# Adaptive layer norm, causal attention and a gated expert layer on one core: the maxima turned at once and one tick position later, products of 512 columns, and the causal mask of the row scores on VectorE

## The chip, the cores and the metric

The kernel runs on one core of a Trainium2 chip. The core has a matrix engine (TensorE), three engines for other work (VectorE, ScalarE, GpSimd) and SyncE, which here issues the transfers. The metric is the device time of one execution in microseconds; lower is better. A time is the median of several executions. The profile is of one more execution, and its rows are times of that one.

## The reference

Four sequences of 512 tokens with 128 features go through a block. The layer norm is scaled and shifted per sequence by values made from a small conditioning input. Then comes causal attention with 16 heads of 8 features, whose result is scaled by a gate and added to the input; a second layer norm; and a mixture of 4 experts, each one a whole encoder layer (attention with 16 heads without a mask, layer norm, a 128-512-128 feed-forward with relu, layer norm). A gate picks 2 experts for each sequence, so the kernel computes 4 causal attentions and 8 expert layers.

```
scores = einsum('bhqd,bhkd->bhqk', q, k) / sqrt(8)
scores = where(causal, scores, -inf)            # the first attention only
att    = einsum('bhqk,bhkd->bhqd', softmax(scores), v)
x      = x + ga * (att @ Wmix + bmix)
h      = layernorm(x) * (1 + cb) + sb
x      = x + gb * sum over 2 experts of weight * encoder_layer(h)
```

## The kernel before

**Units and bodies.** The 12 attentions are units 0 to 11: units 0 to 3 are the causal ones (kind "A"), 4 to 11 the expert layers (kind "B"). The program is a sequence of bodies, one per unit and a few more at either end. A body has 16 ticks, a tick four slots (0 to 3). Body u runs the softmax and the value products of unit u, four ticks for each of four groups of four heads. It also holds the later steps of unit u-1 (output projection, layer norms, feed-forward) and the earlier steps of units u+1 and u+2 (layer norm, q, k, v, and row scores). These steps are named items. The lists ATTN_ITEMS, LATE_ITEMS, EARLY_ITEMS and POST_ITEMS (lines 72 to 103) give each a tick and a slot; an item comes right behind its slot. Every engine walks the same list (walk, line 145) and issues its own part, so the lists set the order on each engine, and semaphores set the rest. Items with the same tick and slot go in the order early, late, attention, post. A name that ends in "-" is the first half of an item on TensorE; only its last half sets a semaphore.

**Two kinds of scores.** Exact maxima of the rows are wanted for the softmax, while the exponentials are made with the keys on the partitions. So the scores are computed twice. The row scores S (score_tile, line 846) have 128 queries on the partitions and up to 512 keys in a row: one product of bf16 parts (72 rows deep), for kind A followed by a second product, id_b times mask_q, which adds -1e30 above the diagonal of the last 128 columns. VectorE takes each tile's row maximum (line 1091). Four ticks later the key scores T (key_scores, line 865) are computed with the negated maxima as three more rows of depth, ScalarE takes their exponential (line 736), and TensorE multiplies with v (P, line 905). In a tick TensorE's order is T0; T1 S0 S1 T2 P; S2; T3 S3 (TENSOR_ORDER). For kind A a tile of tick t of its group has (t+1) x 128 keys in S and 512 - 128 t queries in T.

**From the maxima to the key scores.** When a group's 16 tiles are reduced, item mx on VectorE (split_max, line 1094) splits the 16 negated maxima of each partition into three bf16 parts with four small instructions. Item off on TensorE (turn_off, line 910) turns them from partitions to rows: four transposes of 12 columns (3 parts x 4 heads), one for each tile of queries. ScalarE copies the 12 x 512 result out of PSUM (copy_off, line 752), and SyncE's load_off (line 471) copies it into three rows of qstk, where the first T0 of the group reads it. The item mx stands in slot 3 of a group's last tick, off in slot 3 of the tick behind it.

**The shared banks.** S tiles and the results of the items share four PSUM banks in turn. The n-th user waits until the user four places before it has been read (wait_for_bank, line 836): VectorE's maximum for an S tile, ScalarE's or VectorE's copy for an item. Three more banks hold T, one the value products.

**Products with features on the partitions.** q, k and the four parts of the first feed-forward product are computed as two halves of 256 columns into one bank (to_features and in_bank), one behind the other with no wait between them.

Of the kernel before, what the change touches and what calls it, by code (L numbers as in the profile page):

```python
# [31 lines left out]
P = 128  # L32
NB, S, D = 4, 512, 128
HD = 8
T = S // P
# [21 lines left out]
def kind(u):  # L57
# [15 lines left out]
    (0, 0, "stk3"), (0, 3, "off1"), (1, 0, "vp3"), (3, 3, "mx2"), (4, 3, "off2"), (7, 3, "mx3"), (8, 3, "off3"),  # L73
# [3 lines left out]
    (12, 1, "stk2"), (12, 3, "off0"), (13, 0, "vp2"), (15, 3, "mx1"),  # L77
# [3 lines left out]
        (0, 1, "loadA"), (2, 2, "ln1a"), (3, 1, "nm1"), (8, 0, "hT-"), (8, 0, "hT"), (9, 1, "q-"), (9, 1, "q"),  # L81
        (10, 2, "k-"), (10, 2, "k"), (11, 2, "q2"), (12, 2, "scrq"), (12, 2, "k2"), (13, 2, "scrk"),
    ],
    "B": [
        (2, 0, "loadB"), (6, 0, "q-"), (6, 0, "q"), (7, 0, "k-"), (7, 0, "k"), (8, 2, "q2"), (9, 2, "k2"),
# [21 lines left out]
ONE_PIECE = ("gate", "off0", "off1", "off2", "off3", "out0", "out1", "out2", "out3")  # L107
# [93 lines left out]
def adaln_kernel(nc, x, w_attn, cols_attn, row_attn, w_exp, rows_exp, gate_wT, gate_b, cT, wmod, out):  # L201
    ctx = ExitStack()
    with ctx:
# [101 lines left out]
        mask_q = sb("mask_q", [P, P], BF16)  # L305
# [283 lines left out]
        def _(pool):  # L589
# [10 lines left out]
            chain.link(nc.gpsimd.tensor_copy(mask_q[:, :], neg[:, :]))  # L600
# [118 lines left out]
        def _(act):  # L719
# [98 lines left out]
        def _(pe):  # L818
# [27 lines left out]
            def score_tile(b, tick, c):  # L846
# [6 lines left out]
                if t == 0 and c == 0:  # L853
# [393 lines left out]
```

## Time and profile before

| what | value |
|---|---|
| median of 3 runs | 794.21 us (792.59 to 795.14) |
| profiled execution | 797.59 us |
| its span, first to last instruction | 795.5 us |
| mean granted TensorE clock | 0.951 of 2.4 GHz |
| TensorE busy | 709.3 us, 89% |
| VectorE busy | 576.7 us, 72% |
| ScalarE busy | 491.5 us, 62% |
| GpSimd busy | 258.0 us, 32% |

The causal bodies lie between about 64 and 278 us and the expert bodies between 278 and 750 us; before and behind them the pipeline fills and drains. "Busy" is the time in which at least one instruction of an engine runs. Weight loads of TensorE (PEld) overlap its products (PE). A product's duration holds its way through the array, so products behind one another start at shorter distances than they last. The chain of waits is followed back from the last instruction to what released each step. Waits are idle times of an engine before an instruction, with the instruction that released it.

### The profile page before, as it was taken

Reading aid. Unit: us, or ns where it says so; the run is one execution under the profiler, and the core shown is the slowest. Engines: PE = TensorE matmul, PEld = TensorE weight load, DVE = VectorE, ACT = ScalarE, POOL = GpSimd, SP = SyncE. Lnnn points to the kernel's source line nnn. Section 1 sums busy time; section 2 is a strip of 40 time slices with the busy share of each in tenths; the row PEclk is TensorE's granted clock in tenths of the full one; section 3 lists DMA queues with packets and bytes.
Section 4 is the critical chain, followed back from the end, with each engine's and each line's share of the span. In section 5 each row is a group of like instructions: output and inputs, shape, how many; then the busy total and the mean of one; then the engine's idle time right before and its main releaser. Section 6 shows DMA issues by size and latency. Waiting matters only on the chain.

```text
span 795.5 us, 13359 instructions
## 1 busy us (share of the span) xinstructions
PE 709.3 (89%) x4680; PEld 334.2 (42%) x4680; DVE 576.7 (72%) x1352; ACT 491.5 (62%) x994; POOL 258.0 (32%) x470
## 2 busy tenths in 40 slices
PE   5489998998989989989989999999998999999943
PEld 3245554554543332344335344344433533533422
DVE  3377677776879889887986986887887798697111
ACT  3136666666565766776776676667677667667711
POOL 4212234233150160052352332415415233134263
PEclk9669999998999999999999999999999999999977
DMA  3752432716316425523414414324152332140000
GB/s 87 193 155 62 151 98 61 238 39 213 85 46 185 108 68 153 151 64 117 122 42 150 122 46 147 95 71 148 33 164 63 117 84 59 31 124 2 31 20 13
DMA packets 80042, 78.77 MB, mean 99 GB/s; under 512 B 4260, under 2 KB 76644, under 8 KB 79976
## 3 DMA queue, kind: packets, MB, share of 16 engines
q1 hardware_dynamic: 79976, 77.93, 34.0%
q8 instruction: 37, 0.61, 0.3%
q14 instruction: 29, 0.24, 0.1%
HBM read 44.81 MB, written 32.52 MB: 97 GB/s over the span
## 4 chain that ended last, share of the span: by engine, by line
PE 71%; DVE 19%; POOL 3%; DMA 2%; ACT 2%; issue 2%; SPq 1%; POOLq 0%; DVEq 0%; ACTq 0%
PE pv_ps L905 18%; PE shared L859 17%; PE st_ps L879 16%; DVE row_max L1091 8%; PE shared L947 6%; PE shared L959 4%; PE shared L952 3%; PE shared L916 2%; DVE stats L1038 2%; PE shared L941 2%; PE shared L862 1%; DVE max_parts L1102 1%; PE st_ps L882 1%; DVE max_parts L1104 1%; DMA k_scratch<-k_parts 1%
## 5 line engine op out<-in xcount | busy, mean ns | idle before, releaser
L1091 DVE TENSOR_REDUCE row_max<-shared 128x1 f32<-128x512 f32 (+3 forms) x768 | 435.3, 616 | 111.9 <-PE shared L859 57.5
L736 ACT ACTIVATE probs<-st_ps 128x512 f32<-128x512 f32 (+3 forms) x768 | 376.2, 542 | 164.5 <-PE st_ps L879 103.3
L859 PE MATMUL shared<-kstk,qstk 72*128 72x512 bf16 (+3 forms) x768 | 255.9, 366 | 17.8 <-DVE row_max L1091 13.4
L879 PE MATMUL st_ps<-qstk,kstk 75*128 75x512 bf16 (+3 forms) x768 | 259.3, 361 | 8.3 <-ACT probs L736 8.3
L905 PE MATMUL pv_ps<-probs,vpad 128*32 128x512 f32 (+3 forms) x1536 | 187.4, 560 | 0.7 <-ACT probs L736 0.7
L859 PEld LDWEIGHTS shared<-kstk,qstk 72*128 72x128 bf16 x768 | 76.9, 100 | 189.9 <-DVE row_max L1091 95.0
L879 PEld LDWEIGHTS st_ps<-qstk,kstk 75*128 75x128 bf16 x768 | 75.0, 100 | 70.3 <-ACT probs L736 13.4
L638 POOL COPY vpad<-v_sb 128x128 f32<-128x128 f32 x48 | 13.8, 290 | 160.5 <-PE pv_ps L905 160.5
L905 PEld LDWEIGHTS pv_ps<-probs,vpad 128*32 128x32 f32 x1536 | 30.4, 108 | 66.1 <-ACT probs L736 32.7
L862 PE MATMUL shared<-mask_q,id_b 128*128 128x128 bf16 x256 | 57.4, 234 | 0.0
L655 POOL TENSOR_TENSOR q_r<-q_f,q_parts 128x512 f32<-128x512 f32 x11 | 12.8, 1159 | 134.6 <-ACT q_parts L779 134.6
L882 PE MATMUL st_ps<-mask_k,id_b 128*128 128x128 bf16 x256 | 56.0, 225 | 0.0
L947 PE MATMUL shared<-x_T,w_post 128*128 128x256 f32 x128 | 39.5, 443 | 0.9 <-ACT x_T L806 0.9
L617 POOL TENSOR_SCALAR var_e<-mv 128x4 f32<-128x4 f32 x24 | 5.4, 226 | 102.4 <-DVE mv L1041 101.7
L811 ACT ACTIVATE hid<-shared,w_post 128x512 f32<-128x512 f32 x32 | 22.1, 690 | 26.0 <-PE shared L947 25.9
L916 PE MATMUL shared<-id_b,max_parts 128*12 128x128 bf16 x192 | 19.7, 228 | 19.8 <-DVE row_max L1091 18.4
L1201 DVE TENSOR_TENSOR t<-shared,x 128x128 f32<-128x128 f32 x32 | 9.2, 287 | 35.7 <-PE shared L959 35.7
L959 PEld LDWEIGHTS shared<-w_post,hid 128*128 128x128 f32 x256 | 33.1, 192 | 4.5 <-issue 1.7
L755 ACT ACTIVATE off_rows<-shared 12x512 bf16<-12x512 bf16 x48 | 27.9, 581 | 11.1 <-PE shared L916 10.6
L959 PE MATMUL shared<-w_post,hid 128*128 128x128 f32 x256 | 33.6, 276 | 0.8 <-ACT hid L811 0.8
L947 PEld LDWEIGHTS shared<-x_T,w_post 128*128 128x128 f32 x128 | 28.1, 224 | 8.3 <-issue 1.3
L679 POOL TENSOR_TENSOR x_pre<-h_post,rows_post 128x512 f32<-128x512 f32 x8 | 10.1, 1267 | 55.0 <-DMA x_post<-out_x 36.6
(142 smaller groups left out, 686.4 us busy)
## 6 DMA issues: line engine op xcount, KB each, us to landing
qstk<-q_scratch SPq DMA_DIRECT2D x48, 288.0 KB
kstk<-k_scratch SPq DMA_DIRECT2D x48, 288.0 KB
q_scratch<-q_parts SPq DMA_DIRECT2D x33, 384.0 KB, 3.9
k_scratch<-k_parts SPq DMA_DIRECT2D x33, 384.0 KB, 4.4
w_post<-in_w_exp SPq DMA_DIRECT2D x8, 579.5 KB, 4.9
rows_post<-in_rows_exp SPq DMA_DIRECT2D x8, 384.0 KB, 4.7
w_in<-in_w_exp SPq DMA_DIRECT2D x8, 193.0 KB, 2.6
q_scratch<-q_parts SPq DMA_DIRECT2D x6, 192.0 KB, 4.3
```

The costliest lines, as they stand in the source:

```text
L736: nc.scalar.activation(probs[:, tick % PBUF, slot, lo:S], st_ps[:, (NJ * tick + slot) % RING, lo:S], ACT.Exp, scale=SCALE).then_inc(exp_do ...
L755: nc.scalar.activation(off_rows[:, g % 2, :], bank(b, name).bitcast(BF16)[0:PARTS * NJ, 0:S], ACT.Copy)\
L859: ins = nc.tensor.matmul(dst[:, 0:keys], qstk[0:KROWS, h, t * P:(t + 1) * P], kstk[0:KROWS, h, 0:keys], start=True, stop=(knd == "B"))
L862: ins = nc.tensor.matmul(dst[:, t * P:keys], id_b[:, :], mask_q[:, :], start=False, stop=True)
L879: ins = nc.tensor.matmul(st_ps[:, i % RING, lo:S], kstk[0:KALL, h, key * P:(key + 1) * P], qstk[0:KALL, h, lo:S], start=True, stop=(b.step ...
L882: ins = nc.tensor.matmul(st_ps[:, i % RING, lo:lo + P], id_b[:, :], mask_k[:, :], start=False, stop=True)
L905: ins = nc.tensor.matmul(pv_ps[32 * j:32 * j + 32, lo:S], vpad[:, key, g, j, :], probs[:, s % PBUF, j, lo:S], start=(key == 0 and g % 2 == 0),
L916: ins = nc.tensor.transpose(dst[0:PARTS * NJ, t * P:(t + 1) * P], max_parts[:, g % 2, t, :, :].rearrange("p i j -> p (i j)"), id_b[:, :])
L947: return nc.tensor.matmul(dst, w, src[:, t * S // 2:(t + 1) * S // 2], start=True, stop=True)
L952: return lambda t, dst: nc.tensor.matmul(dst, src[:, t * P:(t + 1) * P], w, start=True, stop=True)
L959: ins = nc.tensor.matmul(bank(b, name)[:, 0:D], hid[:, c, t * P:(t + 1) * P], w_post[:, i:i + D], start=(c == 0), stop=(c == FC - 1))
L1091: v.tensor_reduce(row_max[:, g % 2, t, c:c + 1], shared[:, use.bank(("S", n)), 0:keys], AX.X, ALU.max)\
```

## The change

- **Mask.** The second product of a kind-A row-score tile is left out. VectorE's reduction of such a tile becomes one tensor_tensor_reduce: it adds a 128 x 512 fp32 mask (zeros, then the triangle, shifted so that the triangle meets the last 128 keys), multiplies by -1, writes the tile as bf16 to one of four buffers ("masked") and takes the minimum into neg_max. It waits on max_done for the tile four before it. Kind B keeps tensor_reduce, now negated.
- **One turn.** The maxima lie as (head, tile), the parts as (part, head, tile): 48 columns side by side, turned by one transpose. ScalarE copies 48 x 128, SyncE's transfer moves 48 rows of 128. The four splitting instructions become copy, subtract, copy, subtract.
- **Place.** off moves from slot 3 of a tick to slot 0 of the next one: off0 (12,3) to (13,0), off1 (0,3) to (1,0), off2 (4,3) to (5,0), off3 (8,3) to (9,0).
- **Products.** q, k and ff0 to ff3 are one product of 512 columns each.

```diff
-    (0, 0, "stk3"), (0, 3, "off1"), (1, 0, "vp3"), (3, 3, "mx2"), (4, 3, "off2"), (7, 3, "mx3"), (8, 3, "off3"),
+    (0, 0, "stk3"), (1, 0, "off1"), (1, 0, "vp3"), (3, 3, "mx2"), (5, 0, "off2"), (7, 3, "mx3"), (9, 0, "off3"),
...
-    (12, 1, "stk2"), (12, 3, "off0"), (13, 0, "vp2"), (15, 3, "mx1"),
+    (12, 1, "stk2"), (13, 0, "off0"), (13, 0, "vp2"), (15, 3, "mx1"),
...
-ONE_PIECE = ("gate", "off0", "off1", "off2", "off3", "out0", "out1", "out2", "out3")
+ONE_PIECE = ("off0", "off1", "off2", "off3", "q", "k", "ff0", "ff1", "ff2", "ff3", "out0", "out1", "out2", "out3", "gate")
...
-        row_max = sb("row_max", [P, 2, T, NJ])
-        max_r = sb("max_r", [P, 2, T, NJ])
-        max_parts = sb("max_parts", [P, 2, T, PARTS, NJ], BF16)
-        off_rows = sb("off_rows", [PARTS * NJ, 2, S], BF16)
+        neg_max = sb("neg_max", [P, 2, NJ, T])
+        max_r = sb("max_r", [P, 2, NJ, T])
+        max_parts = sb("max_parts", [P, 2, PARTS, NJ, T], BF16)
+        off_rows = sb("off_rows", [PARTS * NJ * T, 2, P], BF16)
...
-        mask_q = sb("mask_q", [P, P], BF16)
+        mask_q = sb("mask_q", [P, S])
+        masked = sb("masked", [P, BANKS, S], BF16)
...
-            chain.link(nc.gpsimd.tensor_copy(mask_q[:, :], neg[:, :]))
+            nc.gpsimd.memset(mask_q[:, 0:S - P], 0.0)
+            chain.link(nc.gpsimd.tensor_copy(mask_q[:, S - P:S], neg[:, :]))
...
-                nc.scalar.activation(off_rows[:, g % 2, :], bank(b, name).bitcast(BF16)[0:PARTS * NJ, 0:S], ACT.Copy)\
+                nc.scalar.activation(off_rows[:, g % 2, :], bank(b, name).bitcast(BF16)[0:PARTS * NJ * T, 0:P], ACT.Copy)\
...
-                ins = nc.tensor.matmul(dst[:, 0:keys], qstk[0:KROWS, h, t * P:(t + 1) * P], kstk[0:KROWS, h, 0:keys],
-                                       start=True, stop=(knd == "B"))
-                if knd == "A":
-                    ins = nc.tensor.matmul(dst[:, t * P:keys], id_b[:, :], mask_q[:, :], start=False, stop=True)
-                ins.then_inc(s_full, 1)
+                nc.tensor.matmul(dst[:, 0:keys], qstk[0:KROWS, h, t * P:(t + 1) * P], kstk[0:KROWS, h, 0:keys],
+                                 start=True, stop=True).then_inc(s_full, 1)
...
-                for t in range(T):
-                    ins = nc.tensor.transpose(dst[0:PARTS * NJ, t * P:(t + 1) * P],
-                                              max_parts[:, g % 2, t, :, :].rearrange("p i j -> p (i j)"), id_b[:, :])
-                ins.then_inc(misc_full, 1)
+                nc.tensor.transpose(bank(b, name).bitcast(BF16)[0:PARTS * NJ * T, 0:P],
+                                    max_parts[:, g % 2, :, :, :].rearrange("p i j t -> p (i j t)"), id_b[:, :])\
+                  .then_inc(misc_full, 1)
...
-            def to_features(w, src):
-
-                def piece(t, dst):
-                    return nc.tensor.matmul(dst, w, src[:, t * S // 2:(t + 1) * S // 2], start=True, stop=True)
-                return piece
+            def to_features(b, name, w, src):
+
+                wait_for_bank((b.u, name))
+                nc.tensor.matmul(bank(b, name), w, src, start=True, stop=True).then_inc(misc_full, 1)
...
-                v.tensor_reduce(row_max[:, g % 2, t, c:c + 1], shared[:, use.bank(("S", n)), 0:keys], AX.X, ALU.max)\
-                 .then_inc(max_done, 1)
+                scores, found = shared[:, use.bank(("S", n)), 0:keys], neg_max[:, g % 2, c, t:t + 1]
+                if knd == "A":
+                    if n == 0:
+                        dve.wait_ge(consts_made, 1)
+                    wait(dve, max_done, n - (BANKS - 1))
+                    ins = v.tensor_tensor_reduce(masked[:, n % BANKS, 0:keys], scores, mask_q[:, S - keys:S], -1.0, -MASKED,
+                                                 ALU.add, ALU.min, found)
+                else:
+                    ins = v.tensor_reduce(found, scores, AX.X, ALU.max, negate=True)
+                ins.then_inc(max_done, 1)
...
-                chain.link(v.tensor_scalar(max_parts[:, q, :, 0, :], row_max[:, q, :, :], -1.0, None, ALU.mult))
-                chain.link(v.scalar_tensor_tensor(out=max_r[:, q, :, :], in0=row_max[:, q, :, :], scalar=-1.0,
-                                                  in1=max_parts[:, q, :, 0, :], op0=ALU.mult, op1=ALU.subtract))
-                chain.link(v.tensor_copy(max_parts[:, q, :, 1, :], max_r[:, q, :, :]))
+                first, rest = max_parts[:, q, 0, :, :], max_r[:, q, :, :]
+                chain.link(v.tensor_copy(first, neg_max[:, q, :, :]))
+                chain.link(v.tensor_tensor(rest, neg_max[:, q, :, :], first, ALU.subtract))
+                chain.link(v.tensor_copy(max_parts[:, q, 1, :, :], rest))
```

## Rows read from the trace of the kernel before

**Rows 1.** The page: busy time by engine, and the chain that ended last by engine.

```profile
PE 709.3 (89%) x4680; PEld 334.2 (42%) x4680; DVE 576.7 (72%) x1352; ACT 491.5 (62%) x994; POOL 258.0 (32%) x470
...
PE 71%; DVE 19%; POOL 3%; DMA 2%; ACT 2%; issue 2%; SPq 1%; POOLq 0%; DVEq 0%; ACTq 0%
```

**Rows 2.** Busy time by stretch (us): PE, PEld, DVE, ACT, POOL, then PEclk, DMA.

```profile
168.00:221.00 53.00, 48.42 (x442) 27.65 (x441) 38.79 (x112) 33.06 (x81) 14.32 (x24) 0.94 0.41 118
466.00:531.00 65.00, 62.21 (x364) 27.01 (x360) 52.04 (x106) 44.59 (x84) 22.94 (x40) 0.97 0.33 97
160.00:170.00 10.00, 10.00 (x97) 6.67 (x96) 6.78 (x18) 6.35 (x16) 0.00 (x0) 1.00 0.23 62
```

**Rows 3.** TensorE timeline (start us, us, instruction) at 157.3 us, then at 339.6 us.

```profile
157.32 0.22 PE L862 MATMUL shared<-mask_q,id_b 128*128 128x128 bf16 x1
157.38 0.27 PE L879 MATMUL st_ps<-qstk,kstk 75*128 75x256 bf16 x1
...
339.64 1.03 PE L947 MATMUL shared<-h_T,w_in 128*128 128x256 f32 x4
340.51 0.38 PE L879 MATMUL st_ps<-qstk,kstk 75*128 75x512 bf16 x1
```

**Rows 4.** Chain of waits by line, stretch 168 to 221 us.

```profile
by line: PE pv_ps L905 18.8%; PE shared L859 16.6%; PE st_ps L879 14.3%; DVE row_max L1091 7.8%; PE st_ps L882 5.7%; PE shared L862 5.6%; PE shared L952 3.9%; PE shared L916 3.0%; DVE max_r L1100 2.6%; DVE max_parts L1104 2.6%; PE shared L9
```

**Rows 5.** Instruction groups by form: count, busy us, mean ns, idle before.

```profile
L1091 DVE TENSOR_REDUCE row_max<-shared 128x1 f32<-128x512 f32 x576 | 364.4, 683 | 64.8 <-PE shared L859 57.5 <-PE shared L862 3.2
...
L1195 DVE TENSOR_TENSOR t<-shared,x_pre 128x512 f32<-128x512 f32 x8 | 5.5, 691 | 11.9 <-PE shared L952 8.6 <-POOL x_pre L679 3.3
...
L592 POOL MEMSET id_f<- 128x128 f32 x1 | 0.2, 204 | 0.0
...
L1063 DVE MEMSET before<- 128x3 f32 x1 | 0.1, 61 | 0.1
```

**Rows 6.** Durations (ns, min/median/max) of the instructions of one line.

```profile
L1138 DVE TENSOR_TENSOR attn<-shared,recip x24: 423/424/425, 104.5 to 759.6; 128x256 f32<-128x256 f32 x24
...
L916 PE MATMUL shared<-id_b,max_parts x192: 216/219/314, 44.6 to 732.2; 128*12 128x128 bf16 x192
```

**Rows 7.** ScalarE timeline at 191 us: accumulator read and the next activation.

```profile
191.19 0.19 ACT L799 ACTIVATION_READ_ACCUMULATOR h_T<-shared,mod_cols 128x1 f32 x1
191.29 0.43 ACT L736 ACTIVATE probs<-st_ps 128x128 f32<-128x128 f32 x2
```

**Rows 8.** Waits of TensorE (us, times, longest): whole run, then 116.5 to 221 us.

```profile
PE shared L916 <- DVE row_max L1091: 18.4, 13, 2.0
...
PE shared L859 <- DVE row_max L1091: 4.2, 4, 1.1
PE shared L916 <- DVE row_max L1091: 3.4, 3, 2.0
```

**Rows 9.** Timeline of all engines around off3 of an expert body, 348.6 to 353 us.

```profile
348.61 1.01 DVE L1099 TENSOR_SCALAR max_parts<-row_max 128x16 bf16<-128x16 f32 x1
...
350.90 0.38 PE L859 MATMUL shared<-kstk,qstk 72*128 72x512 bf16 x1
350.93 1.15 POOL L655 TENSOR_TENSOR k_r<-k_f,k_parts 128x512 f32<-128x512 f32 x1
351.04 1.08 DVE L1104 TENSOR_TENSOR max_parts<-max_r,max_parts 128x16 bf16<-128x16 f32 x1
...
352.03 2.47 DVE L1091 TENSOR_REDUCE row_max<-shared 128x1 f32<-128x512 f32 x4
...
352.86 0.38 PE L916 MATMUL shared<-id_b,max_parts 128*12 128x128 bf16 x4 [1.58 <-DVE row_max L1091]
```

**Rows 10.** Busy time by stretch (columns as rows 2), 416 to 420 us.

```profile
416.00:418.00 2.00, 1.68 (x8) 1.27 (x9) 1.97 (x4) 1.27 (x3) 1.11 (x2) 0.64 0.06 12
418.00:420.00 2.00, 2.00 (x6) 0.84 (x5) 0.15 (x1) 1.00 (x2) 0.00 (x0) 0.50 0.25 86
```

More of the change, by code:

```diff
@@ L97 @@
         (2, 3, "preB"), (3, 2, "aT-"), (3, 2, "aT"), (5, 1, "opB-"), (5, 1, "opB"), (5, 1, "st3"),
[2 rows of a table removed]
+        (6, 1, "nm3"), (8, 0, "x1T-"), (8, 0, "x1T"), (9, 0, "ff0"), (9, 2, "ff1"),
+        (10, 0, "ff2"), (10, 2, "ff3"),
         (11, 2, "out0"), (12, 0, "out1"), (12, 2, "out2"), (13, 0, "out3"), (13, 0, "st4"),
@@ L913, in turn_off, with in_bank @@
                 wait_for_bank((b.u, name))
-                dst = bank(b, name).bitcast(BF16)
-                for t in range(T):
-                    ins = nc.tensor.transpose(dst[0:PARTS * NJ, t * P:(t + 1) * P],
-                                              max_parts[:, g % 2, t, :, :].rearrange("p i j -> p (i j)"), id_b[:, :])
-                ins.then_inc(misc_full, 1)
-            def in_bank(b, name, columns, piece):
+                nc.tensor.transpose(bank(b, name).bitcast(BF16)[0:PARTS * NJ * T, 0:P],
+                                    max_parts[:, g % 2, :, :, :].rearrange("p i j t -> p (i j t)"), id_b[:, :])\
+                  .then_inc(misc_full, 1)
+            def in_bank(b, name, piece):
                 what, half = name.rstrip("-"), 0 if name[-1] == "-" else 1
@@ L926, in in_bank @@
                 dst = bank(b, what)
-                n = S // columns // 2
+                n = T // 2
                 for t in range(half * n, half * n + n):
-                    ins = piece(t, dst[:, t * columns:(t + 1) * columns])
+                    ins = piece(t, dst[:, t * P:(t + 1) * P])
                 if half:
@@ L972, in item @@
                         pe.wait_ge(norm_ready[0], u + 3)
-                    in_bank(b, name, P, turn(x_n))
+                    in_bank(b, name, turn(x_n))
                 elif what in ("q", "k"):
                     v = u + 2
-                    if name == "q-":
+                    if name == "q":
                         if b.early == "B":
@@ L992, in item @@
                         pe.wait_ge(ev_done, 2 * u)
-                    in_bank(b, name, P, turn_att(int(what[1])))
+                    in_bank(b, name, turn_att(int(what[1])))
                 elif what == "aT":
@@ L996, in item @@
                         evicted(pe, u, "O1")
-                    in_bank(b, name, P, turn(attn))
+                    in_bank(b, name, turn(attn))
                 elif what in ("opA", "opB"):
@@ L1002, in item @@
                             pe.wait_ge(wp_in, (u - NA) * DMA)
-                    in_bank(b, name, P, to_tokens(attn_T, w_a[:, 3 * D:4 * D] if what == "opA" else w_post[:, 0:D]))
+                    in_bank(b, name, to_tokens(attn_T, w_a[:, 3 * D:4 * D] if what == "opA" else w_post[:, 0:D]))
                 elif what == "h2T":
@@ L1006, in item @@
                         pe.wait_ge(norm_ready[1], u)
-                    in_bank(b, name, P, turn(h2_n))
+                    in_bank(b, name, turn(h2_n))
                 elif what == "gate":
@@ L1015, in item @@
                         pe.wait_ge(norm_ready[2], u - NA)
-                    in_bank(b, name, P, turn(x1_n))
+                    in_bank(b, name, turn(x1_n))
                 elif what in ("ff0", "ff1", "ff2", "ff3"):
-                    if name == "ff0-":
+                    if name == "ff0":
                         evicted(pe, u, "x1T")
                     i = D + int(what[2]) * P
-                    in_bank(b, name, S // 2, to_features(w_post[:, i:i + P], x1_T))
+                    to_features(b, name, w_post[:, i:i + P], x1_T[:, :])
                 elif what in ("out0", "out1", "out2", "out3"):
@@ L1098, in split_max @@
                 chain = Chain(dve, parts_chain, 3, unit * NQ + g)
-                chain.link(v.tensor_scalar(max_parts[:, q, :, 0, :], row_max[:, q, :, :], -1.0, None, ALU.mult))
-                chain.link(v.scalar_tensor_tensor(out=max_r[:, q, :, :], in0=row_max[:, q, :, :], scalar=-1.0,
-                                                  in1=max_parts[:, q, :, 0, :], op0=ALU.mult, op1=ALU.subtract))
-                chain.link(v.tensor_copy(max_parts[:, q, :, 1, :], max_r[:, q, :, :]))
+                first, rest = max_parts[:, q, 0, :, :], max_r[:, q, :, :]
+                chain.link(v.tensor_copy(first, neg_max[:, q, :, :]))
+                chain.link(v.tensor_tensor(rest, neg_max[:, q, :, :], first, ALU.subtract))
+                chain.link(v.tensor_copy(max_parts[:, q, 1, :, :], rest))
                 chain.end()
-                v.tensor_tensor(max_parts[:, q, :, 2, :], max_r[:, q, :, :], max_parts[:, q, :, 1, :], ALU.subtract)\
+                v.tensor_tensor(max_parts[:, q, 2, :, :], rest, max_parts[:, q, 1, :, :], ALU.subtract)\
                  .then_inc(parts_ready, 1)
```

10 lines of the change are left out of this document (5 added, 5 removed), and 2 rows, old and new, of the table POST_ITEMS.

## The prediction

> **What bounds the kernel now.** I read the page's busy table first, then its chain of waits, then busy times by body, then the timeline at the places that the change touches. The reader is to see that TensorE is busy 709.3 of 795.5 us against 576.7 for VectorE, and holds 71% of the chain, VectorE 19% [rows 1]. In an expert body (466 to 531 us) TensorE is busy 62.2 of 65, VectorE 52.0; in a causal body (168 to 221) it is 48.4 of 53 against 38.8; in a stretch of a causal body with many extra products TensorE is busy all of 10 us [rows 2]. So time taken off TensorE counts nearly in full in expert bodies. In causal bodies it counts only as long as VectorE keeps its slack, and there the change hands VectorE work.
>
> **Part 1, masks off TensorE.** 256 products with mask_q go. One costs TensorE what passes from its start to the next product's: 157.32 to 157.38, so 0.058 us [rows 3]; 256 times that is 14.8 us, 3.7 per causal body. The chain of 168 to 221 holds 5.6% of 53, 3.0 us, on that line [rows 4]; I count these 3.0, the rest being beside other waits.
>
> **Part 2, the mask on VectorE.** The 256 reductions of the causal bodies become one instruction that adds the mask from SBUF, writes a bf16 tile and reduces. No row shows it, so I bound it. Adding an SBUF operand: a 512-column reduction takes 683 ns, a tensor_tensor of PSUM and SBUF 691, so +8 ns [rows 5]; nothing excludes that this is all, and less is excluded by the same 512 columns through the same engine. GpSimd doesn't hold such an instruction up: the PSUM-and-SBUF multiply takes 423 to 425 ns in all 24 cases [rows 6], while GpSimd is busy 32% of the span [rows 1]. The other end is ScalarE's accumulator read, a row of its own: 0.19 us, and if nothing overlaps it the price is 0.20. But that read starts at 191.19 and the next activation at 191.29, so it costs 0.10 [rows 7]. VectorE's smallest instructions take 61 ns [rows 5]. I take 0.09 per tile, near the 0.10, and keep 0.008 and 0.20 for the range. Then VectorE gains 64 x 0.09 = 5.8 us per causal body and goes from 38.8 to 44.6 of 53: not full, but later wherever TensorE waits for it. Between 116.5 and 221 TensorE stops for row_max 4 times before a score tile and 3 times before the turn of the maxima, 7.6 us in two bodies [rows 8], so 3.5 places a body. At each some six reductions are queued (the ring's four and part of the tick before, my estimate), 6 x 0.09 = 0.54, so +1.9 us per body. The new wait on max_done asks for the reduction four earlier on the same in-order engine; behind it stand only later reductions, and it is met before it is reached.
>
> The page on VectorE of the Trainium skill (VectorE: DVE Perf Modes, section Two Vector instructions with no wait between them) says that an instruction which also writes out its accumulator is two instructions, the main one and the accumulator read. No VectorE row of this trace shows it; ScalarE's rows [rows 7] do for that engine. By this rule the sum is the one below; without it the second rival's.
>
> **Part 3, one turn of 48 columns.** Four transposes per head group become one, for 48 groups. Four start to end take 0.38 us [rows 9] and one 0.219 in the median [rows 6], so (0.38 - 0.219) / 3 = 0.054 between starts; three fewer save 0.16 us, 7.7 in all, 0.64 per body. The larger weight load (48 columns for 12) is behind the product before it. ScalarE's copy shrinks from 512 columns to 128; I count that at nothing, since ScalarE is busy 33 of 53 and 45 of 65 [rows 2].
>
> **Part 4, the turn behind T0 of the next tick.** On TensorE one T0 passes ahead of it, on ScalarE one exponential ahead of the copy; on SyncE's queue no entry lies between the two places, and GpSimd has none. In an expert body at off3 GpSimd holds splitting instructions (two shown) to over 1 us, the reductions of tick 8 start only at 352.03, and TensorE, whose last product (S3) starts at 350.90, stands 1.58 us until 352.86 [rows 9]. The turn still waits for that same reduction; only T0 moves into the gap, 512 columns at 2.4 GHz or 0.21 us. There are 13 such places (18.4 us) [rows 8]: 13 x 0.21 = 2.7 us at most, 0.2 per body taken. Bounds: zero where T0 is itself late, 0.21 where it is ready. The split keeps four instructions on SBUF data, so I price its rewrite at nothing; one more hold of 1 us per body on either side is the bound. The copy to qstk has four times the pieces (48 rows of 256 B) and starts a slot later, but has three ticks, about 10 us (53 / 16 each [rows 2]), until T0 reads it; if that cover went, TensorE would stand at four places in a body.
>
> **Part 5, products of 512 columns.** 56 pairs of halves become single products. Two halves take 0.87 us, 339.64 to 340.51 [rows 3], and the columns are the same: four instructions of 256 columns, 0.85 us at 2.4 GHz if each column passes twice (my estimate), so weight loads hide behind them now. Nothing taken; 0.02 us each, 1.1 in all, at most, and no way to lose, since nothing waits for a half. The longer GpSimd memset at the start, 384 columns beside 0.204 us for 128 [rows 5], is 0.6 us at most, once; taken as nothing.
>
> **The clock.** The same wait one body later is followed by half clock: 0.64 granted from 416 to 418 and 0.50 from 418 to 420, that is 1.2 instead of 2.4 GHz [rows 10]. Of the eleven bodies from 64 to 721 us six show 0.97 and one 0.94; 0.03 x 65 is 2.0 us each, 3.2 in the other, 15 in all (two of these seven bodies stand in [rows 2]). The gap before the turn is cut by T0 but hardly shortened, so I count one fall fewer, -2; bounds -15 (none left) and +8 (the four undisturbed bodies fall too).
>
> **The sum.** Causal body: -3.0 - 0.5 (transposes, the part on the chain) - 0.3 (T0) + 1.9 = -1.9, four times -7.6. Expert body: -0.6 - 0.2 = -0.8, eight times -6.4. Clock -2. Together -16.0. The profiled execution took 797.59 us (span 795.5), so 781.6; it lies 3.4 over the median of 794.21, to which the prediction refers: 778.
>
> **Rivals.** First, slower: VectorE becomes the bound of the causal bodies. At 0.20 us per tile it has 38.8 + 12.8 = 51.6 us of work per body. Of its idle 14.2 us [rows 2] a third, 4.7, stays (my estimate), because it must still wait for the first tile behind each group of other work; the body is 56.3 us, +3.3 against 53, four times +13. With -6.4 of the expert bodies and no gain of clock: 801. It decides from the price at which the causal bodies lose 6.4 in all: 38.8 + 64p + 4.7 = 54.6, p = 0.17. For it: ScalarE's row of 0.19 us. Against: the 0.10 between starts, 61 ns for small VectorE instructions. Second, cheaper: the mask costs 8 ns and the accumulator nothing. Then a causal body gains 3.6, four times 14.4, expert bodies 6.4, and with less waiting three falls of the clock go (5): 768. For it: the 691 against 683. Third, no change: in causal bodies TensorE's gain comes back as waits on VectorE and ScalarE (0), and TensorE, idle more often, falls to half clock in three more bodies (+6), against -6.4 in the expert ones: 794. For it: seven of eleven bodies have such a fall already.
>
> **How the numbers follow.** Forecast 0.52, first rival 0.20, second 0.16, third 0.12. The forecast's own range is 771 to 787 (price 0.06 to 0.12 per tile, clock by one or two falls either way). The range 767 to 800 takes in the second and third rivals and cuts into the first. About 0.3%, 2.4 us, can be told from no change: faster 0.70 (forecast, second rival, a little of the third), same 0.09, slower 0.21.
>
> **What would show it.** The causal reduction's rows on VectorE: main instruction at 290 to 690 ns and perhaps a second row; the distance between starts at 512 columns was 0.59 ((2.47 - 0.683) / 3, from four that start at 352.03 [rows 9]) and should be 0.65 to 0.71. Line L862 gone; causal bodies of 50 to 52 us, expert bodies of 63 to 64.5; one transpose per group with T0 ahead of it; TensorE's wait before the turn still there at off3, 0.2 us shorter. Wrong: causal bodies over 54 us with VectorE over 90% busy, a wait of T0 for off_in, or granted clock under 0.95 over the middle bodies.

## The result, and the profile after

The changed kernel takes 789.01 us (median of nine executions, 784.97 to 793.78), the kernel before 796.93 beside it: ratio 0.9904, 95% interval 0.9877 to 0.9932. The forecast was 16 us less, measured are 8: right in sign and inside the range, half in size. The profiled execution of the changed kernel, 793.78 us, is the slowest of its nine. Ratios leave out executions over 1.5% above a kernel's fastest, among them the profiled ones of e8 and e9, so where a kernel's times scatter (e8, e9, e10) its ratio isn't the quotient of the medians.

The page after, busy time and chain by engine, to be held against [rows 1]: TensorE lost 8 us and 512 instructions, VectorE gained 2 us and lost a third of its share of the chain.

```profile
PE 701.3 (89%) x4168; PEld 289.1 (37%) x4168; DVE 578.7 (73%) x1608; ACT 473.9 (60%) x994; POOL 258.5 (33%) x471
...
PE 67%; DVE 13%; POOL 6%; ACT 6%; issue 4%; DMA 2%; SPq 1%; POOLq 0%; DVEq 0%; ACTq 0%
```

Where the time went is read body by body, cut where ScalarE evicts v. Busy time by stretch (columns as [rows 2]): the kernel before, first stretch, four causal bodies, three expert ones.

```profile
19.10:64.82 45.72, 32.17 (x183) 18.18 (x184) 27.41 (x80) 13.38 (x28) 11.36 (x24) 0.66 0.57 157
64.82:112.33 47.51, 45.10 (x433) 25.62 (x432) 33.64 (x94) 31.79 (x80) 11.82 (x23) 1.00 0.42 116
112.33:163.64 51.31, 46.73 (x447) 27.11 (x446) 38.13 (x114) 32.58 (x82) 16.14 (x29) 1.00 0.44 128
163.64:217.10 53.46, 48.88 (x443) 27.94 (x442) 38.78 (x113) 33.06 (x82) 14.32 (x24) 0.94 0.40 118
217.10:272.77 55.67, 49.94 (x378) 23.56 (x377) 47.76 (x113) 35.16 (x81) 14.34 (x24) 0.97 0.41 117
272.77:332.76 59.99, 55.19 (x315) 19.66 (x314) 51.31 (x113) 41.88 (x83) 13.91 (x23) 0.97 0.42 124
332.76:396.22 63.46, 60.67 (x361) 26.19 (x360) 52.00 (x105) 44.35 (x85) 22.94 (x40) 1.00 0.33 99
461.19:526.15 64.96, 62.17 (x361) 27.01 (x360) 52.00 (x105) 44.55 (x85) 22.94 (x40) 0.97 0.33 96
```

The same stretches of the changed kernel.

```profile
18.96:66.22 47.26, 33.35 (x125) 14.01 (x126) 29.39 (x132) 12.91 (x27) 13.54 (x30) 0.55 0.57 159
66.22:111.96 45.74, 42.03 (x353) 20.40 (x352) 32.89 (x152) 30.29 (x80) 9.71 (x17) 0.98 0.40 115
111.96:163.20 51.24, 44.80 (x367) 22.45 (x366) 39.67 (x177) 31.02 (x82) 16.11 (x28) 0.97 0.44 128
163.20:215.40 52.20, 47.92 (x363) 23.39 (x362) 38.86 (x177) 31.07 (x81) 14.35 (x24) 0.87 0.42 120
215.40:267.84 52.44, 47.06 (x346) 21.09 (x345) 47.09 (x130) 33.56 (x81) 14.36 (x24) 1.00 0.44 125
267.84:329.44 61.60, 56.66 (x299) 18.73 (x298) 51.53 (x113) 40.87 (x83) 13.92 (x23) 0.94 0.41 120
329.44:394.22 64.78, 61.76 (x337) 23.69 (x336) 51.98 (x105) 43.08 (x84) 22.93 (x40) 0.97 0.32 97
459.01:523.80 64.79, 61.77 (x337) 23.76 (x336) 52.00 (x105) 43.09 (x84) 22.93 (x40) 0.97 0.33 97
```

The causal bodies lose 1.8, 0.1, 1.3 and 3.2 us: 6.3 in all, forecast 7.6. The first two expert bodies are 1.6 and 1.3 us longer, the others 0.17 shorter; forecast 0.8 each. Of the 256 masked tiles 48 lie in the first stretch, 64 in each of the next three and 16 in the fourth causal body. Five bodies show a lower granted clock than before, one a higher one. A share of 0.01 in the clock column is 0.02 of the stretch at 1.2 instead of 2.4 GHz, so the body from 163.20 has 52.20 x 0.13 x 2 = 13.6 us at half clock; over the span the records hold 80.9 us before and 108.2 after.

VectorE's new instruction, durations by line: the main row and an accumulator read.

```profile
L1092 DVE CUSTOM_DVE_ANT_0 masked<-shared,mask_q x256: 272/476/692, 29.7 to 228.4; 128x128 bf16<-128x128 f32 x32, 128x256 bf16<-128x256 f32 x32, 128x384 bf16<-128x384 f32 x32, 128x512 bf16<-128x512 f32 x32
L1092 DVE DVE_READ_ACCUMULATOR2_ANT neg_max<- x256: 71/83/85, 29.9 to 229.0; 128x1 f32 x128
```

At 512 columns the main row takes 687 ns (a plain reduction 683 [rows 5]), the read 82. The Trainium skill's page VectorE: DVE Perf Modes, section Two Vector instructions with no wait between them, has such an instruction as two; this trace agrees, with the 82 ns. They are not its price, as the timeline of VectorE shows.

```profile
121.95 0.69 DVE L1092 CUSTOM_DVE_ANT_0 masked<-shared,mask_q 128x512 bf16<-128x512 f32 x1
122.56 0.08 DVE L1092 DVE_READ_ACCUMULATOR2_ANT neg_max<- 128x1 f32 x1
122.56 0.69 DVE L1092 CUSTOM_DVE_ANT_0 masked<-shared,mask_q 128x512 bf16<-128x512 f32 x1
...
123.17 0.69 DVE L1092 CUSTOM_DVE_ANT_0 masked<-shared,mask_q 128x512 bf16<-128x512 f32 x1
```

The read starts together with the next tile's main row and lies beside the end of its own. From start to start it is 0.61 us, where four plain reductions stand at (2.47 - 0.68) / 3 = 0.60 [rows 9]. In trains without a wait the distance grows by 0.013 us at 128, 256, 384 and 512 columns alike: 0.013 us per tile where 0.09 was taken, and 0.61 where the prediction looked for 0.65 to 0.71.

Off3 of an expert body in the changed kernel (the place of [rows 9]), timeline.

```profile
409.93 1.01 DVE L1104 CAST max_parts<-neg_max 128x16 bf16<-128x16 f32 x1
...
411.18 1.14 DVE L1106 CAST max_parts<-max_r 128x16 bf16<-128x16 f32 x1
...
412.21 0.38 PE L861 MATMUL shared<-kstk,qstk 72*128 72x512 bf16 x1
...
412.35 1.08 DVE L1108 TENSOR_TENSOR max_parts<-max_r,max_parts 128x16 bf16<-128x16 f32 x1
...
412.43 0.38 PE L878 MATMUL st_ps<-qstk,kstk 75*128 75x512 bf16 x1
...
413.35 2.47 DVE L1095 TENSOR_REDUCE neg_max<-shared 128x1 f32<-128x512 f32 x4
...
414.18 0.22 PE L913 MATMUL shared<-id_b,max_parts 128*48 128x128 bf16 x1 [1.37 <-DVE neg_max L1095]
...
414.78 1.10 PE L944 MATMUL shared<-x_T,w_post 128*128 128x512 f32 x2 [0.38 <-ACT off_rows L757]
```

The same ff0 in the kernel before.

```profile
353.18 0.39 PE L879 MATMUL st_ps<-qstk,kstk 75*128 75x512 bf16 x1
...
353.28 0.59 ACT L755 ACTIVATE off_rows<-shared 12x512 bf16<-12x512 bf16 x1 [0.61 <-PE shared L916]
...
353.46 1.10 PE L947 MATMUL shared<-x_T,w_post 128*128 128x256 f32 x4
```

The turn's bank comes free with the first of the four reductions, ff0's bank with the second (by the order of the users of the four banks in the code; the profile after names ScalarE's copy of the turn, which ends at about the same time; in the kernel before ff0 starts while that copy still runs). The second ends at 413.35 + 0.596 + 0.683 = 414.63 and ff0 starts 0.15 us later; before, 352.03 + 1.28 = 353.31, and again 0.15 to 353.46. From S3's start to ff0's it is 2.57 us after and 2.56 before (350.90 [rows 9] to 353.46). One product instead of four and T0 in front of it fit into a wait that ends where it did.

### The profile page after: what moved, and what is told of

The parts are those of the page before. It is cut to its first block, busy times and chain, and to the rows that moved or that the text cites. A ratio compares the mean times of both kernels' runs of the same rounds, so it can differ in the third digit from the quotient of the medians.

```text
span 792.0 us, 12845 instructions
## 1 busy us (share of the span) xinstructions
PE 701.3 (89%) x4168; PEld 289.1 (37%) x4168; DVE 578.7 (73%) x1608; ACT 473.9 (60%) x994; POOL 258.5 (33%) x471
## 4 chain that ended last, share of the span: by engine, by line
PE 67%; DVE 13%; POOL 6%; ACT 6%; issue 4%; DMA 2%; SPq 1%; POOLq 0%; DVEq 0%; ACTq 0%
PE pv_ps L904 18%; PE shared L861 16%; PE st_ps L878 15%; PE shared L944 6%; DVE neg_max L1095 5%; PE shared L955 4%; PE shared L948 3%; ACT probs L738 3%; PE shared L938 2%; POOL x_n L632 2%; PE shared L932 1%; DVE masked L1092 1%; PE st_ps L881 1%; DVE stats L1034 1%; POOL rstd L620 1%
## 5 line engine op out<-in xcount | busy, mean ns | idle before, releaser
L1095 DVE TENSOR_REDUCE neg_max<-shared 128x1 f32<-128x512 f32 x512 | 324.1, 683 | 61.6 <-PE shared L861 57.6
L878 PE MATMUL st_ps<-qstk,kstk 75*128 75x512 bf16 (+3 forms) x768 | 265.3, 364 | 9.4 <-ACT probs L738 8.9
L904 PE MATMUL pv_ps<-probs,vpad 128*32 128x512 f32 (+3 forms) x1536 | 194.3, 579 | 0.7 <-ACT probs L738 0.7
L861 PEld LDWEIGHTS shared<-kstk,qstk 72*128 72x128 bf16 x768 | 74.8, 100 | 207.7 <-DVE neg_max L1095 78.9
L1092 DVE CUSTOM_DVE_ANT_0 masked<-shared,mask_q 128x128 bf16<-128x128 f32 (+3 forms) x256 | 112.7, 486 | 44.6 <-PE shared L861 43.7
L881 PE MATMUL st_ps<-mask_k,id_b 128*128 128x128 bf16 x256 | 57.7, 232 | 0.0
L944 PE MATMUL shared<-x_T,w_post 128*128 128x512 f32 x64 | 36.6, 665 | 3.2 <-ACT off_rows L757 1.9
L881 PEld LDWEIGHTS st_ps<-mask_k,id_b 128*128 128x128 bf16 x256 | 26.8, 105 | 13.4 <-issue 4.4
L913 PE MATMUL shared<-id_b,max_parts 128*48 128x128 bf16 x48 | 11.2, 233 | 17.7 <-DVE neg_max L1095 10.4
L620 POOL TENSOR_TENSOR rstd<-var_e,minus_half 128x4 f32<-128x4 f32 x24 | 24.9, 1038 | 2.0
```

The lines of the kernel that those rows point to most:

```text
L620: c.link(pool_tt(rstd0[:, i, :], var_e[:, i, :], minus_half[:, :], ALU.pow))
L878: ins = nc.tensor.matmul(st_ps[:, i % RING, lo:S], kstk[0:KALL, h, key * P:(key + 1) * P], qstk[0:KALL, h, lo:S], start=True, stop=(b.step ...
L881: ins = nc.tensor.matmul(st_ps[:, i % RING, lo:lo + P], id_b[:, :], mask_k[:, :], start=False, stop=True)
L904: ins = nc.tensor.matmul(pv_ps[32 * j:32 * j + 32, lo:S], vpad[:, key, g, j, :], probs[:, s % PBUF, j, lo:S], start=(key == 0 and g % 2 == 0),
L944: nc.tensor.matmul(bank(b, name), w, src, start=True, stop=True).then_inc(misc_full, 1)
L1092: ins = v.tensor_tensor_reduce(masked[:, n % BANKS, 0:keys], scores, mask_q[:, S - keys:S], -1.0, -MASKED, ALU.add, ALU.min, found)
```

## The experiments

Each kernel ran beside the kernel before (795.1 to 797.5 us).

**e1, e2, e3: the parts alone**, on the kernel before. e1: the mask added by VectorE, maximum and turns as before. e2: one turn of 48 columns at the new places. e3: the products of 512.

```
e1  -ins = nc.tensor.matmul(dst[:, t * P:keys], id_b[:, :], mask_q[:, :], ...)
    +ins = v.tensor_tensor_reduce(masked[...], scores, mask_q[:, S - keys:S], 1.0, MASKED, ALU.add, ALU.max, found)
e2  -(4, 3, "off2") ... (8, 3, "off3")
    +(5, 0, "off2") ... (9, 0, "off3")     and one transpose of (i j t) for four
e3  -(9, 0, "ff0-"), (9, 0, "ff0")
    +(9, 0, "ff0")                         and so for q, k, ff1 to ff3
```

> The kernel before with the causal mask on VectorE alone (the sum and the maximum in one instruction; turns, places and halves as before). Theory A: the mask pays on TensorE in the causal bodies and VectorE's extra row of 82 ns costs little there, but the fill of the pipeline stays at half clock longer, as it does after the change (+1.5 us). Causal bodies 1 to 2 us shorter each, expert bodies 64.8 to 65 as before; ratio 0.991 to 0.997. Theory B: VectorE's extra row eats what TensorE saves, and the change's gain comes from the turn: ratio 0.999 to 1.006. Theory C: the mask is the whole gain and the other parts cost something: ratio 0.985 to 0.990.

> The kernel before with one turn of 48 columns at the next tick's first slot alone. Theory A: each turn is about 0.16 us shorter on TensorE, but where TensorE stands before the turn at tick 8 of an expert body, VectorE's release of the second row-score bank sets the start of the first feed-forward product, whatever the turn takes; expert bodies stay at 64.7 to 65, causal bodies lose 0.3 to 0.8 us each; ratio 0.995 to 0.999. Theory B: the turn carries the change's gain: ratio 0.988 to 0.992, expert bodies 64 or less. Theory C: the new place costs something: ratio over 1.000.

> The kernel before with q, k and the feed-forward products as one product of 512 columns each alone. Theories A and B: no effect, ratio 0.998 to 1.002. Theory C: the long product is in somebody's way (ScalarE gets no earlier start, a weight load shows): ratio 1.002 to 1.01.

Measured: e1 797.92 us, 1.0025 [0.9996, 1.0053]; e2 794.26, 0.9981 [0.9956, 1.0006]; e3 795.35, 0.9996 [0.9968, 1.0023]. None differs clearly from no change, and their product is 1.000 where the whole gives 0.990: the parts don't add. e1's ratio is theory B's, but e2's is theory A's, so neither holds for both. The later expert bodies stand at 64.9 to 65.1 us in all three, with 64.96 before, so neither turn nor products are worth anything clear there; 0.13 is spread, as e1, which changes nothing in these bodies, has 65.09. e1's second and third causal bodies are longer than before, 53.8 and 54.6 us, with 7 and 17 us at half clock.

**e4, e5: GpSimd's x1 work later**, on the changed kernel and on the kernel before; with those two they make a square.

```
-(6, 1, "nm3"), ... (9, 2, "ff1")
+(6, 1, "nm3"), ... (9, 1, "x1f"), (9, 2, "ff1")     # x1f: the lines from row_t to x1_ready
```

> The changed kernel with one thing moved: on GpSimd's queue the scaling and shifting of x1 (three instructions, 3 us) goes from right behind the normalisation at tick 6 to tick 9 of an expert body, so that it no longer holds VectorE's splitting of the maxima at tick 7. Theory A: the split at tick 7 shrinks from 3.4 to under 2 us, TensorE's wait before the turn of tick 9 (1.4 us) and the one before the first feed-forward product (0.4) go, TensorE's clock stays full in most expert bodies, each of them 2 to 3 us shorter; ratio to the kernel before 0.962 to 0.975, about 770 us. Theory B: that wait is not what sets the expert bodies; they stay at 64 to 65 and the ratio at 0.988 to 0.993. Between them: the wait goes but the clock still falls, 1.2 to 1.6 us per expert body, ratio 0.975 to 0.981.

> The kernel before with one edit only: in an expert body GpSimd's scaling and shifting of x1 (L690, L692) is an item of its own at tick 9, slot 1, and no longer follows the normalising at tick 6. With e4 (the same edit on the changed kernel: 774.66 us, expert bodies 61.37 us each) this makes a square of four. Theory E (in an expert body the turn of 48 columns and the 512-column products are worth what the prediction said, about 0.6 to 0.8 us, but this is hidden as long as VectorE, held by GpSimd's x1 work, releases the row bank that ff0 needs): with the stall gone from both, the expert bodies here stand at 61.4 + 0.7 = 62.1 us, the causal ones where they are in the kernel before, and the time is 774.7 + 6 (causal) + 8 x 0.7 = about 786. Rival F (the two parts are worth nothing in an expert body, whatever VectorE does): expert bodies 61.3 to 61.5, time about 781.

Measured: e4 774.66, 0.9734 [0.9695, 0.9773]; e5 779.65, 0.98 [0.9765, 0.9836]. Rows of e5, then of e4: an expert body each, and the turn in it with the product behind it.

```profile
391.19:452.89 61.70, 60.49 (x361) 26.18 (x360) 49.66 (x106) 44.08 (x85) 22.86 (x40) 1.00 0.39 111
...
407.78 0.17 DVE L1104 CAST max_parts<-max_r 128x16 bf16<-128x16 f32 x1
...
409.65 0.39 PE L918 MATMUL shared<-id_b,max_parts 128*12 128x128 bf16 x4
...
409.98 0.39 PE L881 MATMUL st_ps<-qstk,kstk 75*128 75x512 bf16 x1
```

```profile
388.74:450.10 61.36, 60.09 (x337) 23.45 (x336) 49.64 (x105) 42.76 (x84) 22.87 (x40) 1.00 0.39 112
...
407.25 0.24 PE L915 MATMUL shared<-id_b,max_parts 128*48 128x128 bf16 x1
...
407.42 1.12 PE L946 MATMUL shared<-x_T,w_post 128*128 128x512 f32 x2
```

VectorE's step on 16 elements takes 0.17 us where it was held 1.14; the stall and the half clock behind it are gone in both, and an expert body is 3.3 to 3.4 us shorter. With the stall gone the change is worth 0.34 us per expert body: more than the 0.17 with it, less than theory E's 0.7, and e5's time lies below both forecasts, nearer to rival F's 781. The turn does give 0.16 (0.33 to 0.17 between starts), but at three of four places; at off1 it is 0.32 against 0.30, and the two products that now stand right behind a turn, ff0 and out3 (the last output product), each take 0.10 us longer to the next start. At off1 and out3 the new place does this, not the larger products: e2, with the turn at the new place but the halves kept, has the 0.30 and the 0.10 as well, e15, with the larger products and the old places, neither. For ff0 no run separates the two.

**e6, e7: the mask back on TensorE**, in the changed kernel and in e4.

```
-ins = v.tensor_tensor_reduce(masked[...], scores, mask_q[...], -1.0, -MASKED, ALU.add, ALU.min, found)
+ins = v.tensor_reduce(found, scores, AX.X, ALU.max, negate=True)
+ins = nc.tensor.matmul(dst[:, t * P:keys], id_b[:, :], neg[:, :], start=False, stop=True)     # TensorE, knd "A"
```

> The changed kernel with the causal mask of the row scores back on TensorE (the product of 128 by keys - t*128 columns into the row bank) and the plain reduction on VectorE; the turn of 48 columns at its new place and the products of 512 columns stay. Theory M (the mask part is worth what the prediction's sum gave it: -3.0 us of TensorE and +1.9 us of VectorE in each of five causal bodies, so -1.1 each): 789 + 5.5 = 794 to 795, expert bodies unchanged at 64.8. Rival N (taking TensorE work out of the causal bodies lets the clock fall there and the gain goes back): 788 to 790, with less time at half clock in the causal bodies than in the changed kernel (108.2 us in all there).

> e4 (the changed kernel with x1's scaling later, 774.66 us) with the causal mask of the row scores back on TensorE as in e6. Its expert bodies have neither the stall nor the mask, so what differs from e4 is the causal bodies alone. Theory M: 774.7 + 5.5 = 780, causal bodies 1.1 us longer each. Rival N (the clock falls in the causal bodies where TensorE has less to do): 773 to 776, and the half-clock stretches of 10 to 14 us at 117 and 145 us gone or shorter.

Measured: e6 794.93, 0.9977 [0.9955, 0.9998]; e7 779.08, 0.9787 [0.9751, 0.9823]. Theory M has both times, but not its reason: instead of being 1.1 longer each the causal bodies differ by -7.2 to +6.0 us, as the falls lie. The fourth one takes 58.5 us in both, with 14 us at half clock, and 52.4 in the changed kernel and in e4, without any.

**e8: the first stretch filled.** e4 with idle products.

```
+if b.u == -1:
+    for _ in range(3):
+        nc.tensor.matmul(st_ps[:, 2, 0:P], id_b[:, :], mask_k[:, :], start=True, stop=True)
```

> e4 (774.66 us) with three extra products of 128 columns (identity by the key mask, into a bank of the column scores that nothing reads yet) behind each row-score product of the first stretch, u = -1, before any column score is made; they add nothing to the output. In e4 TensorE shows half clock for 34 us there (21.7 to 55.9 us). Theory C (the clock of this stretch costs time: the changed kernel's first stretch became 1.5 us longer when its half-clock time went from 31 to 44 us): half clock in the first 60 us under 20 us, first body 1.5 to 3 us shorter, 771.5 to 773. Rival (the first stretch is bound by loads, VectorE and GpSimd): 774 to 776, body as in e4 (45.1 us).

Measured: 774.76 (765.49 to 781.89), 0.9638 [0.9587, 0.9689]. The first stretch is 39.2 us for 42.6, as theory C has it, but the median is the rival's, and e9, e10 and the changed kernel show 42.2 to 47.3 there with and without the products: what sets this stretch stays open. In the profiled execution (777.62 us) the third causal body takes the gain back. It does the same work in e8 as in e4 and in the changed kernel; row of e8, then of e4.

```profile
160.61:215.97 55.36, 51.08 (x363) 24.70 (x362) 39.04 (x177) 31.52 (x82) 14.36 (x24) 0.82 0.40 114
```

```profile
164.98:213.34 48.36, 43.62 (x363) 22.07 (x362) 38.51 (x177) 30.96 (x82) 14.34 (x24) 0.96 0.45 130
```

By the clock records 20.5 instead of 3.4 us are at half clock, for 7.0 us: 0.41 us lost per us. The changed kernel lies between, 52.20 us with 13.65 at half clock: 0.38. The Trainium skill (TensorE: Matmul & The Clock Gate, section Terms) puts the loss at half of the throttled time; here it is a little less.

**e9 to e12: GpSimd's h2 work later too** (L674 to L678 as an item "h2f" at tick 9, slot 1), on e4, e8, e5, and on e8 with the mask on TensorE.

```
-(6, 1, "nm2"), (11, 0, "h2T-")
+(6, 1, "nm2"), (9, 1, "h2f"), (11, 0, "h2T-")
```

> e4 (the changed kernel with x1's scaling at tick 9; 774.66 us) with the same done in the causal bodies: GpSimd's scaling and shifting of h2 (L674 to L678, 0.5 + 1.3 + 1.3 us) becomes an item of its own at tick 9, slot 1, instead of following the normalising at tick 6. Theory G (GpSimd's 512-column work holds VectorE's four 16-element steps at 1.1 to 1.3 us, the row banks come free late, TensorE idles and then shows half clock; in e4 at 117.3 for 10.2 us and at 144.6 for 13.7 us, at 0.42 us lost per us of half clock): the body of 57.7 us comes to 48 to 51, half-clock time falls from 91 us to under 70, 764 to 769. Rival V (VectorE itself is full there with its masked reductions, 3.27 of the 3.30 us ahead of the fall, whatever GpSimd does): 773 to 776, and falls of 10 us and more stay in the causal bodies.

> e8 (e4 with the products that fill the first stretch; runs from 765.5 to 781.9 us) with h2's scaling at tick 9 as in e9. Theory G: the falls of 13.65 us at 140.4 and 195.0 us go with the hold, the runs lie together at 759 to 766. Rival V: the runs scatter as e8's did, median 770 to 777.

> The kernel before with both pieces of GpSimd work later (x1's in expert bodies as in e5, 779.65 us, and h2's in causal bodies). With e9 this is a second square. Theory G: TensorE's waits for row_max after 181 and 235 us and the half clock behind them (3.4 to 6.8 us each) go, four causal bodies gain 1.5 to 2 each, 772 to 774; the change is then worth what differs to e9, 5 to 8 us. Rival V: in the kernel before VectorE isn't full, so little changes: 778 to 780.

> e10 with the mask of the row scores back on TensorE (turn of 48 columns, products of 512, both pieces of GpSimd work later, the first stretch filled). Theory G: without the hold the mask is worth its full -3 us of TensorE in each causal body where no fall of the clock takes it back, so this is 4 to 10 us slower than e10: 767 to 771, body from 215 us at 52 to 54 instead of e7's 58.5. Rival V (the masked reductions fill VectorE, TensorE idles and the clock falls): this one is as fast as e10 or faster, with less scatter.

Measured: e9 770.65, 0.967 [0.9632, 0.9708]; e10 764.57 (756.17 to 776.49), 0.9574 [0.952, 0.9628]; e11 771.14, 0.9704 [0.9664, 0.9744]; e12 763.03 (762.2 to 765.2), 0.9592 [0.9561, 0.9623]. In the kernel before (e11) the hold was worth what theory G said, and a little more, and the first expert body gains 4.8 us in e9. But with both pieces moved the change is worth only 0.5 us (e11 to e9), where theory G said 5 to 8. The long falls stay in e9 and e10, where VectorE masks, and are absent from e12. So the falls and e10's scatter are rival V's, and so is the forecast of e12; e9's median lies between the two forecasts, and e10's in theory G's. V's reason, a full VectorE, is what e13 tries.

**e13, e14: both masks, half the masks**, on e12. e13 adds VectorE's masked reduction and keeps TensorE's product (the mask is added twice); e14 has VectorE mask c < 2 and TensorE c >= 2.

```
e13 +if knd == "A":            e14 +if knd == "A" and c < 2:
    +    ins = v.tensor_tensor_reduce(...)
```

> e12 (763.03 us, clock 0.977) with the masked reduction on VectorE as well: the mask of the row scores is added twice, once by TensorE into the bank and once by VectorE, so that TensorE does what it does in e12 and VectorE what it does in e10. Against e12 this is VectorE's price alone, against e10 TensorE's relief alone. Theory V (it is VectorE's longer row that TensorE waits for, and the clock falls behind such waits): falls of 10 us and more in the causal bodies as in e10, clock 0.955 to 0.965, 768 to 775. Rival W (the falls come because TensorE has less to do): no such fall, clock 0.975, and only the prediction's +1.9 per causal body at most: 763 to 770.

> e12 with the mask of half of the row scores (columns c = 0 and 1 of each four) on VectorE and of the other half on TensorE. By theory V it lies between e12 and the undisturbed e10: causal bodies 1 us shorter than e12's, VectorE's rows 2.8 us shorter per body than in e10, so fewer falls: 758 to 761, clock 0.97 or more. By rival W, falls of 10 us and more come back: 763 to 768.

Measured: e13 764.87 (763.54 to 765.56), clock 0.977, 0.9601 [0.9575, 0.9628]; e14 760.04 (757.62 to 766.2), 0.9551 [0.9516, 0.9586]. First to third causal body, busy time by stretch: e11 (the kernel before with both pieces later) has 47.57, 50.29 and 49.10 us without half clock; e12, e13 and e10 follow.

```profile
61.02:107.97 46.95, 44.25 (x417) 24.27 (x416) 33.62 (x94) 30.54 (x79) 11.81 (x23) 1.00 0.42 118
107.97:157.90 49.93, 46.14 (x431) 25.80 (x430) 37.08 (x114) 31.24 (x83) 16.09 (x29) 1.00 0.44 131
157.90:206.48 48.58, 45.38 (x427) 25.40 (x426) 37.37 (x113) 31.22 (x82) 14.32 (x24) 1.00 0.46 129
```

```profile
61.12:108.23 47.11, 44.38 (x417) 24.23 (x416) 34.37 (x158) 30.61 (x80) 11.90 (x23) 1.00 0.41 118
108.23:158.36 50.13, 46.19 (x431) 25.80 (x430) 37.92 (x178) 31.29 (x83) 16.17 (x28) 1.00 0.45 131
158.36:207.05 48.69, 45.39 (x427) 25.41 (x426) 38.19 (x177) 31.27 (x81) 14.38 (x24) 1.00 0.45 129
```

```profile
60.62:105.67 45.05, 41.24 (x353) 20.15 (x352) 33.93 (x158) 30.02 (x80) 11.86 (x23) 1.00 0.42 122
105.67:159.42 53.75, 49.16 (x367) 23.52 (x366) 38.00 (x177) 31.15 (x82) 16.08 (x28) 0.87 0.44 122
159.42:205.92 46.50, 42.01 (x363) 21.52 (x362) 38.17 (x177) 30.54 (x81) 14.35 (x24) 1.00 0.48 135
```

e12 to e13 is VectorE's row alone: +0.8 us of its work in each body, the body +0.16, +0.20, +0.11 us, and no fall. e13 to e10 is TensorE's relief alone: -2.06 and -2.19 us where the clock holds; TensorE's busy time drops by 3.1 and 3.4, a third comes back as idle time. In the middle body the clock falls, and it is 3.6 us longer. So e13 speaks for rival W, against theory V: VectorE's longer row by itself makes no fall (clock 0.972 to 0.977 in six executions); with TensorE's work less beside the same VectorE it falls (e10: 0.944 to 0.973). e14's time is theory V's, though, not W's: half of the relief (the first two causal bodies 1.2 and 1.0 us shorter than e12's) came with one fall of 3.4 us, not with long ones. V's reason for it, 2.8 us less VectorE work per body, is 0.4 at 0.013 per tile. e14's interval overlaps e12's, so which of the two is faster isn't shown. Both beat the changed kernel and the one before, most of it by GpSimd's moved work.

**e15: the turns back ahead of T0**, the rest as changed.

```
-(5, 0, "off2"), (9, 0, "off3"), (13, 0, "off0")
+(4, 3, "off2"), (8, 3, "off3"), (12, 3, "off0")     and (0, 3, "off1")
```

> The changed kernel with the turns of the maxima back at slot 3 of the tick before (ahead of T0); the 48 columns, the products of 512 and the mask on VectorE stay. If the move past T0 was given back in the expert bodies, as the trace reads (from the score tile ahead of the turn to ff0's first product 2.57 us in the changed kernel, 2.56 in the kernel before), these bodies stay at 64.7 to 64.9 us and the time at 787 to 791. If the move was worth what the prediction said (0.2 us in each expert body, 0.3 in each causal one), it is 2.8 us slower: 791 to 793.

Measured: 792.72 (784.03 to 794.06), 0.9925 [0.988, 0.9969]; later expert bodies 64.68 to 64.75 us, with the changed kernel's 64.79. The move is worth nothing there. The time is the other reading's, but its interval overlaps the changed kernel's, and the profiled execution has two more falls of 10 and 3 us in the fourth causal body.

## Why the prediction was wrong by half

**The first step that failed is the expert body's -0.8** (Parts 3 and 4, eight times, -6.4). Measured is -0.17 where the clock is equal. The prediction had read that the turn waits for the reduction that starts at 352.03 and that only T0 moves into the gap, and still counted 0.2 for T0 and 0.64 for the transposes on top. It didn't ask what waits behind the turn: ff0, for the second reduction of the same four. At off3 both gains lie in that wait; e15 shows T0's at nothing, e4 and e5 the transposes' at 0.16 in three groups of four, of which 0.2 comes back behind the turns.

**The second is the clock, put at -2: it was a loss of about 6.** Between the two profiled executions half clock grew by 27 us, 12 of it in the first stretch, whose length varies by itself. The rest, 15 us at 0.41, is 6.3 us. The first two expert bodies are longer for this alone: one fall of 3.4 us more each, about +1.5. The term's bounds, -15 and +8, held it. Its sign was wrong because the falls were tied to the one wait before the turn in expert bodies; those in causal bodies were counted, but what TensorE did ahead of them was not looked at. One of these, busy time by stretch of the changed kernel: TensorE at half load ahead of the fall.

```profile
126.00:129.40 3.40, 1.70 (x15) 0.72 (x15) 2.92 (x14) 1.57 (x4) 1.51 (x2) 1.00 0.19 44
129.40:132.80 3.40, 3.40 (x12) 1.37 (x8) 0.54 (x3) 0.96 (x2) 0.00 (x0) 0.50 0.56 158
```

The profiled execution has more of it than most: its granted clock is 0.933, and the six executions of 785 to 789 us have 0.938 to 0.941. The nine executions' median lies 4.8 us under the profiled one, so the 8 us measured hold less of this loss than the 3.5 between the two spans.

**The causal body's -1.9 was near by luck, three terms too large with different signs.** Undisturbed, in bodies with all 64 masked tiles, it is -0.5 (turns and products, e11 to e12; forecast -0.8) + 0.15 (e12 to e13; forecast +1.9) - 2.1 (e13 to e10; forecast -3.0) = -2.4. The price per tile failed: 0.10 between ScalarE's starts was carried over to VectorE, where it is 0.013, near the bound of 0.008. With it the count of six queued reductions at 3.5 places gives 0.27, not far from the 0.15. The chain's 3.0 for the mask products was a third too much, as a third of TensorE's time comes back as idle time. And four bodies of 64 tiles were counted, where only three hold them.

**The account leaves 2.3 us open.** Three causal bodies at -2.4, the fourth at -0.4 (52.81 in e11, 52.44 in the changed kernel, neither at half clock) make -7.6, the forecast's own number by luck; eight expert bodies at -0.17 make -1.4. With +6.3 for the clock in the bodies and +1.5 in the first stretch it is -1.2, and the spans differ by 792.0 - 795.5 = -3.5. What remains is in the causal bodies: by difference to those of e11 and e10, with the half clock taken out, they hold stalls of some 4 us in the kernel before and 2 in the changed one (estimates), which e11 and e10, with GpSimd's h2 work moved, don't have. Why they became fewer was not followed.

So the first rival falls: VectorE doesn't bind, at 0.8 us more work per body. The second had the mask's price nearly right (8 ns for 13), but the falls became more and not fewer. The third had the clock (+6) and not the gain in the causal bodies. None had the whole.

## What to carry to other kernels

When a wait is on the path, list the next two instructions behind it and what each waits for, before counting anything put into it or taken from it as a gain. Take an instruction's price from the distance between starts on its own engine: the sum of its two rows said 0.086 us more, the starts 0.013. Work taken off TensorE is worth its time only where TensorE then stays busy: here a relief of 2 us per body came with falls of 13.65 us that cost nearly 6, and half of the relief (e14) was no slower and scattered less (757.6 to 766.2 us, e10 756.2 to 776.5). Look first for what makes the wait: moving two pieces of GpSimd work by three ticks gave 24 us (e11), three times the whole change.

## What the hardware showed that was not expected

Several of VectorE's steps on 16 elements took 1.0 to 1.1 us, casts among them, while GpSimd worked on 512 columns, and 0.17 with that work moved, while reductions from PSUM kept 683 ns beside it. The masked reduction has a second row of 82 ns, its accumulator read, and yet costs VectorE only 13 ns more than the plain one. The same work in one body took 48.4, 52.2 and 55.4 us, with 3.4, 13.65 and 20.5 us of it at half clock (e4, the changed kernel, e8). And a parts-wise test misled: three parts that alone gave 0.25% loss, 0.19% and 0.04% gain gave 1.0% together.
